# A two-layer graph network: the first layer's table of products by relation replaced by rows of x and sums by relation

**Trace summary.** The page is one execution under the profiler, slowest core; times in us unless marked ns, Lnnn a source line. Parts: engine busy times, 40 slices in busy tenths (PEclk is TensorE's granted clock), DMA queues, the critical chain, the costliest instruction groups (busy, mean ns, idle before and its releaser), DMA issues.

```text
span 4052.1 us, 79889 instructions
## 1 busy us (share of the span) xinstructions
PE 2232.3 (55%) x16127; PEld 1956.3 (48%) x16128; DVE 1896.2 (47%) x8496; ACT 1515.1 (37%) x8437; POOL 2899.3 (72%) x3106
## 2 busy tenths in 40 slices
PE   5833444444444444444445666666666667666666
PEld 1333433333343333343434566666666666566666
DVE  6722222222222222222225666666666666666664
ACT  4800000000000000000003677677667677677675
POOL 3067777777777777777776777777777777777775
PEclk8956656665565566556656778777778777778777
DMA  7821111111111111111112222222222222222221
GB/s 241 330 55 30 31 29 31 29 31 29 31 30 31 30 30 31 30 31 30 31 29 52 62 62 66 60 61 63 61 63 63 61 64 63 60 63 62 61 63 45
DMA packets 211767, 235.76 MB, mean 58 GB/s; under 512 B 124613, under 2 KB 124662, under 8 KB 211286
## 3 DMA queue, kind: packets, MB, share of 16 engines
q0 software_dynamic: 96960, 99.48, 12.9%
q1 hardware_dynamic: 114454, 133.24, 10.8%
HBM read 169.88 MB, written 62.61 MB: 57 GB/s over the span
## 4 chain that ended last, share of the span: by engine, by line
POOL 32%; issue 26%; PE 11%; DVE 10%; ACT 9%; DVEq 6%; ACTq 3%; DMA 1%; SPq 1%; POOLq 0%
POOL gat L556 32%; ACT picked L688 5%; DVE picked L973 5%; PE bank L1057 4%; DVEq L364 3%; PE bank L1037 2%; ACTq L364 2%; DVE onehot L341 2%; DVEq L811 2%; DVE r L988 2%; PE bank L1123 1%; ACT oh_t L680 1%; PE bank L1135 1%; SPq L395 1%; PE bank L1137 1%
## 5 line engine op out<-in xcount | busy, mean ns | idle before, releaser
L556 POOL DMA_INDIRECT gat<-y_tab,idx x1563 | 1475.7, 944 | 601.5 <-issue 473.0
L556 POOL DMA_INDIRECT gat<-p_tab,idx x1467 | 1384.2, 944 | 475.9 <-issue 432.4
L1057 PE MATMUL bank<-onehot,gat 128*65 128x128 f32 x3126 | 703.6, 417 | 1028.5 <-issue 752.6
L1057 PEld LDWEIGHTS bank<-onehot,gat 128*65 128x65 f32 x3126 | 636.4, 227 | 1079.7 <-issue 1079.7
L688 ACT ACTIVATE picked<-acc 64x1 f32 x6912 | 772.5, 195 | 255.6 <-issue 246.9
L973 DVE TENSOR_TENSOR picked<-acc,zero 64x1 f32<-64x1 f32 x5376 | 704.7, 159 | 211.4 <-issue 205.5
L629 ACT ACTIVATE xs<-acc 65x256 f32 (+3 forms) x98 | 40.0, 408 | 1496.8 <-DVE acc L814 1496.8
L1057 PE MATMUL bank<-onehot,r 128*64 128x128 f32 x3126 | 462.6, 311 | 191.6 <-ACT r L695 191.3
L807 DVE COPY idx<-rel_i 128x8 int32 (+1 forms) x200 | 34.8, 175 | 1102.3 <-PE bank L1057 1098.9
L1057 PEld LDWEIGHTS bank<-onehot,r 128*64 128x64 f32 x3126 | 410.3, 159 | 210.7 <-ACT r L695 203.4
L341 DVE TENSOR_TENSOR onehot<-bank,dloc 128x1024 f32<-128x1024 f32 x392 | 477.8, 1219 | 69.9 <-issue 64.2
(11 more groups left out here) (122 smaller groups left out, 1871.2 us busy)
## 6 DMA issues: line engine op xcount, KB each, us to landing
y_tab<-onehot SPq DMA_DIRECT2D x98, 512.0 KB, 2.7
ea<-edge_t SPq DMA_DIRECT2D x196, 256.0 KB
gat<-y_tab,idx POOLq DMA_INDIRECT x1563, 2.4
gat<-p_tab,idx POOLq DMA_INDIRECT x1467
qwin<-q_tab SPq DMA_DIRECT2D x196, 48.0 KB
acc<-x_t SPq DMA_DIRECT2D x2, 2869.0 KB, 26.5
q_tab<-q_st SPq DMA_DIRECT2D x49, 96.0 KB, 1.8
p_tab<-p_st SPq DMA_DIRECT2D x49, 64.0 KB, 1.7
```

What stands on the lines that cost most here:

```text
L556: pool.indirect_dma_start(gat[:, t.slot, j, 0:D], None, table, bass.IndirectOffsetOnAxis(ap=idx[:, t.slot, j:j + 1], axis=0)).then_inc(gat ...
L1057: mm = pe.matmul(ps[0:width, 0:W], rows[:, j, :], hot[:, j * W:(j + 1) * W], start=(j == 0), stop=(j == n - 1))
```

**Old kernel.**

- Median of three runs: 4060.32 us (4053.36 to 4061.04)
- Profiled execution: 4054.07 us, span 4052.1 us
- GpSimd (POOL) busy: 2899.3 us, 72%
- TensorE products (PE) busy: 2232.3 us, 55%
- TensorE weight loads (PEld) busy: 1956.3 us, 48%
- VectorE (DVE) busy: 1896.2 us, 47%
- ScalarE (ACT) busy: 1515.1 us, 37%
- Bytes read from and written to HBM: 169.88 and 62.61 MB

**Task.**

```python
def layer_0(feat, weight, src, dst, etypes):
    h_src = feat[src]
    msg = 0
    for r in range(16):
        msg = msg + h_src * (etypes == r)[:, None] @ weight[r]
    return segment_sum(msg, dst, 12500)

def layer_1(x, edge_attr, ..., src, dst):
    h = silu(concat([edge_attr, x[src], x[dst]]) @ W1_msg + b1_msg)
    m = segment_mean(h @ W2_msg + b2_msg, dst)
    return silu(concat([x, m]) @ W1_upd + b1_upd) @ W2_upd + b2_upd

x = layernorm(x + layer_0(x, weight, src, dst, edge_type))
x = layernorm(x + layer_1(x, edge_attr, ..., src, dst))
```

**Modification.** The first layer gathers rows of `x` itself and multiplies by the relations after the sum. Each gathered row is put twice side by side, once times "relation below 8" and once times "relation 8 or above" (`by_side`, VectorE). The one-hot's 128 columns become 8 relations by 16 destinations, and TensorE adds each tile at its own offset into two half-group banks of 8 by 64, which a product with zeros clears first. VectorE adds both banks of a group to `agg`, a ring of 1024 nodes by relation. A chunk's rows are then the sum of eight products with the relation matrices (`relations`). Edges stand in tiles of 128 consecutive ones. The last tile of each fourth group (47 of them) isn't gathered: ScalarE copies 24 and VectorE 8 of its columns in each of four groups. The first 32 gathers stand ahead of the wait for the preparation, which VectorE does from a copy of the destination list on every partition. The second layer keeps its split of 36 and 28; its sums go to a ring of 1024 columns, with a row that counts the edges, and its loops are unrolled 16 groups instead of 8.

```diff
-y_tab = nc.dram_tensor("y_tab", (NP * R, D), F32).ap()
+LAP = 16; H = 2; WH = 64; WT = 16; RING = 1024
+BY_1, BY_2 = 1, 2
+ACT_1, DVE_1 = 24, 8
+ACT_2, DVE_2 = 36, 28
+agg = sb("agg", [P, HR, RING + WH])
...
 # GpSimd
+pool.wait_ge(s_src0, 16)
+for s in range(U):
+    for j in range(T):
+        gather(gat[:, s, j, 0:D], src_i[:, s * T + j:s * T + j + 1], x_rows, r_gat[s])
...
-    pipeline(pool, NG, 0, gather(r_idx, r_gat, y_tab, tiles))
+pool.wait_ge(s_base, 1)
+    pipeline(pool, NG, 0, gather_step(r_idx, r_gat, x_rows, by_pool_1, U))
...
 # VectorE
+def by_side(t, first, n, rows):
+    to = apart[:, t.slot % 2, first:first + n, :].rearrange("p t (s f) -> p t s f", s=2)
+    side = sides[:, bass.ds(t.n * T + first, n), :]
+    return dve.tensor_tensor(
+        to, rows.rearrange("p t (a f) -> p t a f", a=1).to_broadcast([P, n, 2, D]),
+        side.rearrange("p t (s a) -> p t s a", a=1).to_broadcast([P, n, 2, D]), ALU.mult)
...
 def rel_step(at):
     if t := at(0):
-        wait_from(dve, r_seg, t, U)
-        window_onehot(dve, onehot[:, t.slot, :], dloc_of(t.n)).then_inc(r_hot, 1)
+        wait_from(dve, r_seg, t, U, H)
+        window_onehot(dve, onehot[:, t.slot, :], key[:, bass.ds(t.n * T, T)]).then_inc(r_hot, 1)
+    if is_picked(t := at(-U)):
...
+        for e, node in node_values(dve, t, ACT_1, DVE_1, ACT_1 + DVE_1):
+            ins = dve.tensor_tensor(picked[0:D, t.place // U % 2, e:e + 1],
+                                    tabs[0:D, bass.ds(node, 1)], zero[0:D, :], ALU.add)
     if t := at(1):
-        dve.wait_ge(r_seg, t.n + 1)
-        put_idx(t.n + U, t.slot, rel_i, r_idx)
-        add_window(t, seg[t.slot % 2], D1, r_acc)
+        dve.wait_ge(r_gat[t.slot], gathered_1(t))
+        wait_from(dve, r_seg, t, 2, H)
+        n = by_pool_1(t)
+        if by_engine_1(t):
+            dve.wait_ge(r_tr, t.round)
+            by_side(t, n, BY_1, mid_ps[:, 2 * P:2 * P + BY_1 * D].rearrange("p (t f) -> p t f", f=D))
+        by_side(t, 0, n, gat[:, t.slot, 0:n, 0:D]).then_inc(r_two, 1)
+        dve.wait_ge(r_two, t.n + 1)
+        put_idx(t.n + U, t.slot, r_idx)
+    if t := at(2):
+        _, at_ = nc.values_load_multi_w_load_instructions(
+            roff_i[0:1, bass.ds(t.n * H, H)], engines=[dve.engine], min_val=0, max_val=RING - 1, ...)
...
+        for h in range(H):
+            dve.wait_ge(r_seg, t.n * H + (h + 1))
+            wait_from(dve, r_acc, t, 1, H, h)
+            win = agg[:, :, bass.ds(at_[h], WH)]
+            ps = half_ps[t.slot % 2 * H + h][:, :].rearrange("p (k n) -> p k n", n=WH)
+            dve.tensor_tensor(win, ps, win, ALU.add).then_inc(r_acc, 1)
...
 # TensorE
+def relations(t):
+    cols = agg[:, :, ring_cols(t)]
+    for k in range(HR):
+        mm = pe.matmul(mid_ps[0:D, 0:2 * P], w_st[:, k, :], cols[:, k, :],
+                       start=(k == 0), stop=(k == HR - 1 and t.place > 0))
...
-        pe.wait_ge(r_gat[t.slot], gathered(t))
-        wait_from(pe, r_acc, t, 2)
-        segment_sums(seg[t.slot % 2], gat[:, t.slot, :, :], D1, onehot[:, t.slot, :], tiles(t))\
-            .then_inc(r_seg, 1)
+        _, at_ = nc.values_load_multi_w_load_instructions(
+            toff_i[0:1, bass.ds(t.n * T, T)], engines=[pe.engine], min_val=0, max_val=WH - WT, ...)
+        pe.wait_ge(r_hot, t.n + 1)
+        pe.wait_ge(r_two, t.n + 1)
+        for h in range(H):
+            ps = half_ps[t.slot % 2 * H + h]
+            wait_from(pe, r_acc, t, 2, H, h + 1 - H)
+            here = [j for j in range(h * T // H, (h + 1) * T // H) if j < tiles(t)]
+            mm = pe.matmul(ps[:, :], zero_bf[0:1, 0:P], zero_bf[0:1, 0:512], start=True, stop=not here)
+            to = ps[:, :].rearrange("p (k n) -> p k n", n=WH)
+            for j in here:
+                hot = onehot[:, t.slot, j * W:(j + 1) * W]
+                mm = pe.matmul(to[:, :, bass.ds(at_[j], WT)], apart[:, t.slot % 2, j, :],
+                               hot.rearrange("p (k n) -> p k n", n=WT), start=False, stop=(j == here[-1]))
+            mm.then_inc(r_seg, 1)
...
 # ScalarE
+        for e, node in node_values(act, t, 0, ACT_1, ACT_1 + DVE_1):
+            ins = act.activation(picked[0:D, t.place // U % 2, e:e + 1],
+                                 tabs[0:D, bass.ds(node, 1)], ACT.Copy)
```

More of the change, by code:

```diff
@@ L195, in gnn_kernel @@
-        bank = [ctx.enter_context(nc.psum_tensor(f"bank{i}", [P, 512], F32)) for i in range(6)]
-        bank_t = [ctx.enter_context(nc.psum_tensor(f"bank_t{i}", [P, GE], BF16)) for i in range(2)]
+        rel_l = sb("rel_l", [P, T], I32)
+        dst_l = sb("dst_l", [P, T], I32)
+        agg_1 = agg[:, :, :].rearrange("p k n -> p (k n)")
+        r = agg_1[:, 0:U * T * D1].rearrange("p (u t f) -> p u t f", u=U, t=T)
+        ea = agg_1[:, 2080:2080 + U * GE // 2].rearrange("p (u e) -> p u e", u=U)
@@ new lines, in gnn_kernel @@
+        oh_t = agg_1[:, 4128:4128 + GE].bitcast(BF16).rearrange("p (u e) -> p u e", u=2)
+        q_gat = agg_1[:, 5152:5152 + 768].bitcast(BF16).rearrange("p (t k f) -> p t k f", t=T, k=3)
+        by_rel = agg_1[:, 5920:5920 + R * D].rearrange("p (r f) -> p r f", r=R)
+        two = agg_1[:, 6944:6944 + P]
+        two_t = agg_1[:, 7072:7072 + P]
+        mask = agg_1[:, 7200:7200 + R]
+        ring = agg_1[0:D1, 7216:7216 + RING + W]
+        toff_i = lists[0:1, 0:NT]
+        roff_i = lists[32:33, 0:NG * H]
@@ new lines, in gnn_kernel, with spare @@
+        base_i = lists[32:33, NG * H:NG * (H + 1)]
+        eoff_i = lists[32:33, NG * (H + 1):NG * (H + 2)]
+        rows_i = lists[D:D1, 0:U * BY_ENGINE * P].rearrange("p (u e) -> p u e", u=U)
+        zero_bf = lists[D:D1, U * BY_ENGINE * P:U * BY_ENGINE * P + 256].bitcast(BF16)
+        x1u_1 = x1u[:, :, :].rearrange("p b f -> p (b f)")
+        at_ = iter(range(0, NB * 2 * D))
+        def spare(n, rows=P):
+            first = next(at_)
+            for _ in range(n - 1):
+                next(at_)
+            return x1u_1[0:rows, first:first + n]
@@ new lines, in gnn_kernel @@
+        tb_i = spare(NT).bitcast(I32)
+        low_i = tb_i
+        tb_f = spare(NT)
+        g_off = tb_f
+        tb_c, d_1, t_off = spare(NT), spare(NT), spare(NT)
+        part, part_hi, low, lim, up = (spare(NG * H) for _ in range(5))
+        part_i = spare(NG * H).bitcast(I32)
+        iota_s = spare(W)
+        center, w_raw, w_u1b, w_m2t, w_u2 = (spare(n, k) for n, k in ((D, D), (4 * D, D), (D, D), (D1, D), (D, D1)))
+        onehot_1 = onehot[:, :, :].rearrange("p u e -> p (u e)")
+        hot_bf = onehot_1.bitcast(BF16)
@@ new lines, in gnn_kernel @@
+        apart_1 = apart[:, :, :, :].rearrange("p s t f -> p (s t f)")
+        dst_i = apart_1[:, 0:NT].bitcast(I32)
+        rel_i = onehot_1[:, 0:NT].bitcast(I32)
+        qwin = apart_1[:, 0:384].bitcast(BF16).rearrange("p (u f) -> p u f", u=U)
+        pre_u = apart_1[:, 384:384 + 2 * D].rearrange("p (b f) -> p b f", b=2)
+        fin = apart_1[:, 512:512 + 2 * D].rearrange("p (b f) -> p b f", b=2)
+        hu_t = apart_1[0:D1, 640:640 + 2 * P]
+        bank = [ctx.enter_context(nc.psum_tensor(f"bank{i}", [P, 512], F32)) for i in range(8)]
@@ L314, in tiles, with by_engine_1, by_engine_2, by_pool_1 @@
             return T_LAST if isinstance(t.n, int) and t.n == NG - 1 else T
-        def gathered(t):
-            return (t.round * T + tiles(t)) * 16
-        def by_engine(t):
+        def by_engine_1(t):
+            return t.slot == U - 1 and not (isinstance(t.n, int) and t.n in (U - 1, NG - 1))
+        def by_engine_2(t):
             return t.slot == U - 1 and not (isinstance(t.n, int) and t.n == NG - 1)
[L324 to L330, removed]
-        def is_picked(t):
-            return t and not (isinstance(t.n, int) and t.n >= NG - U)
+        def by_pool_1(t):
+            return T - BY_1 if by_engine_1(t) else tiles(t)
+        def by_pool_2(t):
+            return T - BY_2 if by_engine_2(t) else tiles(t)
+        def gathered_1(t):
+            if t.slot < U - 1 or (isinstance(t.n, int) and t.n == U - 1):
+                return (t.round * T + tiles(t)) * 16
+            return (t.round * (T - BY_1) + BY_1 + by_pool_1(t)) * 16
+        def gathered_2(t):
+            return (t.round * (T - BY_2 if t.slot == U - 1 else T) + by_pool_2(t)) * 16
+        def is_picked(t):
+            return t and not (isinstance(t.n, int) and (t.n >= NG - U))
+        PICKED_1 = max(((NG - 1) // LAP * LAP + U - 1) // U, NC - 2)
+        LOADS_1 = max((NC - 1) // U * U + U - 1, NC - 2)
+        LOADS_2 = max((NG - 1) // LAP * LAP // U + 1, NC - 2)
+        def node_values(eng, t, before, count, of):
+            start = BY_ENGINE * P - U * of + t.slot * of + before
+            for first in range(start, start + count, LOADED):
+                n = min(LOADED, start + count - first)
+                _, nodes_ = nc.values_load_multi_w_load_instructions(
+                    rows_i[0:1, t.place // U, first:first + n], engines=[eng.engine], min_val=0,
```

(159 more changed lines are left out.)

878 lines of the change are left out of this document (413 added, 465 removed).

**Outcome.** Run time went down by 4.6%.

The kernel after takes 3870.43 us (median of four runs, 3869.91 to 3870.96) beside 4059.72 us before (four runs too): a ratio of 0.9537, 95% interval 0.952 to 0.9553. Its profiled execution took 3870.96 us, with a span of 3869.2 us.

A forecast was written before the change was run, and what follows sets the result against it. GpSimd's gathers were taken to bound both layers: first layer's gathers ending near 1912 us, a 32 us gap and 1868 us kept give 3812 us of span, plus 8 us for a measured time; forecast 3825 us, range 3780 to 3940.

The forecast's parts named there:

- the table's time ahead of the gathers: First layer's start: gathers began only near 212 us, after the table of products; without it the first 32 run during preparation.
- Copies instead of 47 gathers: First layer: column copies take 47 tiles from GpSimd, leaving 1484 gathers behind the first 32, at 1.25 us each.
- The prologue: Kernel's start: 32 gathers during preparation, then a wait for VectorE's passes (about 28 us); gathers flow again at some 60 us.
- The first layer's pitch: First layer's gathers behind the first 32: 1484 at 1.25 us, 1852 us, ending near 1912 us.
- The gap between the layers: From the first layer's last gathers to the second layer's first: 32 us instead of 22.
- the longer chain: First layer's last two chunks: relation products, deviation and split, the reason for a gap of 32 us instead of 22.
- kept as it was: Second layer: 1868 us from its first gathers to the end of the span, taken over unchanged.
- less than 9.7 us a group: Condition on the other engines: a group stays under 9.7 us; VectorE near 6.5 us, TensorE about 6 us.
- The sum: Whole kernel: 1912 + 32 + 1868 = 3812 us of span, and 8 us more for a measured time.
- The 8 us put on top: Whole kernel: 8 us added to the 3812 us of span for a measured time.
- The way to the other side: First layer: TensorE's offset reads and weight loads, locked with VectorE, stretch groups to 11.2 us; kernel 4120 us; slower: chance 0.04.

**Why the prediction was nearly right, and where it was short.**

I forecast 3825 us, 3780 to 3940; it is 3870.4 us, a gain of 189 us where I saw 235. The mechanism held; two terms of the sum were short by 30 us each, and I had named neither as a way to be wrong. The range held because it left 115 us above the forecast.

- **The main cause is that the table's time ahead of the gathers is gone.** The step was that GpSimd's gathers pace both layers and start only when the table of products is written. It held. The first gather moved from 213.2 to 5.8 us, 207 us, more than the whole gain of 183 us in the spans. With only 20 of the 98 blocks of the table written, the kernel before began its gathers 126 us earlier and was 136 us shorter, at the same 1.25 us a gather. I called that pace nine tenths of the way to back to back, which no row gives: a gather takes 0.944 us and 0.30 us to issue, so at 1.25 us they stood back to back.
- **Copies instead of 47 gathers.** They were counted at 1.25 us each. With the copies taken out the kernel took 3926.7 us, 56 us more: 1.20 us each. Near; but only 44 us of it lie in the first layer, because without the copies the gathers were also held up less (955 ns on average instead of 965).
- **The prologue.** I let gathers flow again at 60 us; VectorE's preparation was done at 36 us and the gathers never paused, the 33rd at 55.9 us. The first 32 took 50 us instead of the 40 of the usual pace; what made them slower was not tested. Against the forecast these are 4 us.
- **The first layer's pitch was mis-sized.** 1484 gathers at 1.25 us should take 1852 us; they took 1884, mean 965 instead of 944 ns. The new multiplication by sides is a VectorE instruction with two SBUF inputs. A gather that starts under it finishes no sooner than some 0.82 us after it: 192 gathers started so and took 1.09 us on average, 27.5 us more in sum than the others' pace. With its rows read from PSUM, same length, same place, the gathers are back at 944 ns and the kernel takes 3842.4 us: 28 us. The Trainium skill, "SBUF — State Buffer", section "Who interferes with whom", says that a VectorE instruction with two SBUF inputs contends with a GpSimd instruction that reads SBUF; this trace agrees, for a gather that reads its list of rows from there. The same section of the Trainium skill tells of a probe in which a `tensor_tensor` did not stall a DMA, and infers a reason; for these gathers the measurement says otherwise. The forecast asked only whether VectorE had time for the multiplication, not what it would do to its neighbour. VectorE did have the time: it was busy 5.3 us a group and TensorE 6.1, where I had put 6.5 and 6.
- **The gap between the layers.** Put at 32 us, measured 31.3. Right in size; the longer chain that I gave as its reason was not tested by itself.
- **The second layer was not kept as it was.** I kept 1868 us from its first gather to the end; it took 1898. I wrote that the engines beside GpSimd need less than 9.7 us a group, and checked this for the first layer only. In the second, VectorE's turn (its time from one group to the next) was already longer than the 9.38 us of a group's gathers: before, the lead of three groups that GpSimd has by its four buffers lasted until 3554 us, and GpSimd's waits above its plain issue cost under 9 us. The change added about 0.2 us a group to the turn (304.6 us for 32 groups before, 467.4 for 48 after), the lead was gone 800 us into the layer, and GpSimd waited 35.6 us above plain issue. Two additions were tried alone. With the offsets beside the node numbers on one partition, so that VectorE's register loads no longer alternate between two, the load of one value falls from 536 to 317 ns, the turn to about 9.5 us, the waits to 1.2 us and the kernel to 3825.8 us. With the edge count and its reciprocal left out the turn is 9.59 us, the waits are 14.6 us and the kernel takes 3837.9 us. Either alone removes 21 us or more of the waits, while the change had added only 27 to them. So their gains can't be added: what is lost is the turn's excess over the gathers' 9.38 us, once the lead is used up. Not all of the 44.7 and 32.6 us between these kernels is such waits: 3.5 us are the gathers' own time in the second layer, which differs between executions, and 7 us lie in the first layer, where neither run changed anything. With four copies moved from VectorE to ScalarE the turn grew to 9.9 us and the kernel took 3893.5 us, so ScalarE has no room for four more.
- **The sum.** 3812 us of span, +28 for the end of the first layer's gathers, -1 for the gap, +30 for the second layer make 3869. The 8 us put on top for the measured time were under 2.
- **The way to the other side** was a first layer stretched to 11.2 us a group by TensorE's offset reads in step with VectorE. It fell: from 400 to 1900 us VectorE's multiplication waited 335 us for gathers, and TensorE 223 us for that multiplication.

Not settled: why a VectorE register load is longer after one from another partition. It is not partition 32 or 64 alone: ScalarE reads only node numbers, from partition 64, and its longest load was 1.14 us after and 1.10 before; SyncE reads one value at a time from partition 32, 279 ns after, and read it from partition 0 before, 268 ns.

**What to carry to other kernels.**

When one engine's queue paces a kernel, time ahead of its first instruction counts in full, and so does nearly all the time of an instruction taken off it. But look at the neighbours twice: at what a new VectorE instruction reads, if GpSimd gathers under it, and at how near the second-longest turn is to the pacing one, in the stages too that the change hardly touches. A turn 0.2 us longer is free while the lead lasts and then costs in every group; where GpSimd first waits above plain issue in a layer tells how much is left.

**What the runs showed of the hardware.**

- VectorE's register load of one value takes 317 ns when the lists that it reads in turn lie on one partition and 536 ns when they lie on partitions 64 and 32; the load of 16 values behind it went from 1.11 to 1.33 us at the longest. Moving one list, with no instruction changed, took the second layer's gathers from 1872.0 to 1832.6 us, 34 us of it by fewer waits of GpSimd.
- A multiplication of 1.1 to 1.2 us with both inputs in SBUF holds up a gather that starts under it: the gather ends some 0.82 us after it, up to 1.99 us long, and the mean of all 1484 is 965 instead of 944 ns. With one input in PSUM it doesn't. VectorE's column copies have both inputs in SBUF too, but at 0.16 us each they don't show: under 28 of them a group the second layer's gathers take 946 ns.
- The gathers' own mean time differs a little between executions of the same second layer: 943 to 946 ns, 3.5 us for 1467 of them.
